# State-space stage of a graph network: where the products with B lie, and how the spread rows of B and C share PSUM

**Profile.** The page is one execution under the profiler, slowest core; times in us unless marked ns, Lnnn a source line. Parts: engine busy times, 40 slices in busy tenths (PEclk is TensorE's granted clock), DMA queues, the critical chain, the costliest instruction groups (busy, mean ns, idle before and its releaser), DMA issues. The chain is left out here.

```text
span 9318.5 us, 112711 instructions
## 1 busy us (share of the span) xinstructions
PE 5342.7 (57%) x17403; PEld 3566.6 (38%) x17404; DVE 5992.1 (64%) x11869; ACT 3369.0 (36%) x10505; POOL 5971.7 (64%) x5944
## 2 busy tenths in 40 slices
PE   0023155555576766577756655565757775577772
PEld 0011044444333332344435434444644443444441
DVE  9989344444699999666667744444356665655556
ACT  0001033332344444688852200000168886133331
POOL 4787777775688887677751157775067775177772
PEclk9999977776677777777768777777877776677775
DMA  1011133334100000445550023333045554244544
GB/s 30 1 15 33 51 104 105 105 105 87 37 11 12 11 11 7 123 133 132 132 100 20 28 83 105 104 105 81 24 113 132 132 132 101 79 131 130 130 130 93
DMA packets 396569, 744.27 MB, mean 80 GB/s; under 512 B 136784, under 2 KB 217696, under 8 KB 395808
## 3 DMA queue, kind: packets, MB, share of 16 engines
q0 software_dynamic: 254432, 564.71, 24.3%
q1 hardware_dynamic: 142016, 178.33, 6.8%
HBM read 685.83 MB, written 56.81 MB: 80 GB/s over the span
## 5 line engine op out<-in xcount | busy, mean ns | idle before, releaser
L689 POOL DMA_INDIRECT pass_g<-tab,pass_stage x3328 | 3166.6, 952 | 1187.0 <-issue 1011.6
L710 PE MATMUL pass_agg<-pass_msg,pass_oh 128*128 128x260 f32 (+2 forms) x6656 | 2525.7, 546 | 796.9 <-ACT pass_msg L659 429.1
L760 DVE TENSOR_TENSOR acc<-acc,pass_agg 128x260 f32 (+2 forms) x4160 | 1762.5, 424 | 1561.2 <-PE pass_agg L710 1138.1
L710 PEld LDWEIGHTS pass_agg<-pass_msg,pass_oh 128*128 128x128 f32 x6656 | 1717.6, 274 | 1481.9 <-ACT pass_msg L659 508.0
L659 ACT ACTIVATE pass_msg<-pass_g,pass_msg 128x64 f32<-128x64 f32 (+1 forms) x7488 | 1954.0, 351 | 10.2
L161 POOL DMA_INDIRECT by_dst<-mamba_spay,mamba_sidx x782 | 1014.8, 1298 | 255.3 <-issue 227.9
L199 POOL DMA_INDIRECT by_src<-place_spay,place_sidx x782 | 829.7, 1061 | 310.7 <-issue 237.6
L689 POOL DMA_INDIRECT pass_g<-table,pass_stage x832 | 788.9, 948 | 269.5 <-issue 253.3
L710 PE MATMUL pass_agg<-pass_g,pass_oh 128*128 128x258 f32 x1664 | 611.0, 545 | 480.6 <-DMA pass_g<-tab,pass_stage 427.0
L698 PE MATMUL pass_ed<-pass_edb,pass_ohT 128*128 x2520 | 340.9, 185 | 776.2 <-issue 677.7
L1157 PE MATMUL mamba_pY<-mamba_hC,ident 128*128 128x448 f32 x896 | 540.9, 740 | 353.7 <-DVE mamba_hC L1447 353.5
(11 more groups left out here) (317 smaller groups left out, 6550.2 us busy)
## 6 DMA issues: line engine op xcount, KB each, us to landing
pass_row<-local_rows SPq DMA_DIRECT2D x318, 256.0 KB
pass_g<-tab,pass_stage POOLq DMA_INDIRECT x3328
pass_g<-table,pass_stage POOLq DMA_INDIRECT x832
tab<-node_row SPq DMA_DIRECT2D x14, 910.0 KB, 4.6
by_src<-place_spay,place_sidx POOLq DMA_INDIRECT x782, 2.1
by_dst<-mamba_spay,mamba_sidx POOLq DMA_INDIRECT x782
node_hin<-tab SPq DMA_DIRECT2D x7, 910.0 KB
tab<-node_row SPq DMA_DIRECT2D x7, 899.5 KB, 5.2
```

Of the source, the lines that this page charges most:

```text
L689: pool.indirect_dma_start(out=g[:, k, j, 0:gw], out_offset=None, in_=table, in_offset=bass.IndirectOffsetOnAxis(ap=stage[:, k, j:j + 1], a ...
L710: pe.matmul(p_agg[j % 4][:, 0:mw], oh[:, k, j, :], msg[:, k % MD, j, 0:mw], start=True, stop=True).then_inc(agg, 1)
L760: dve.tensor_tensor(acc[:, tid, 0:mw], acc[:, tid, 0:mw], p_agg[j % 4][:, 0:mw], ALU.add).then_inc(added, 1)
```

**Timings so far.**

- time, median of 3: 9315.58 us
- time of the profiled execution: 9320.21 us
- its span: 9318.5 us
- VectorE busy in the whole span: 5992.1 us (64%)
- TensorE busy in the whole span: 5342.7 us (57%)
- first and last start of a product with B: 2456.6 and 3731.6 us
- scans (VectorE): 448, 490.0 us, 1135 ns each
- products with B (VectorE): 448, 256.4 us, 613 ns each
- products with C (VectorE): 448, 254.6 us, 609 ns each
- additions (TensorE): 896 passes, 540.9 us
- scatter (GpSimd): 782, last start 3715.5 us

**Task.**

```python
dbc = xc @ x_proj_w.T
dt = jax.nn.softplus(dbc[:, :DT_RANK] @ dt_proj_w.T + dt_proj_b)
Bm = dbc[:, DT_RANK:DT_RANK + D_STATE]
Cm = dbc[:, DT_RANK + D_STATE:]
A = -jnp.exp(A_log)
dA = jnp.exp(dt[:, :, None] * A)
dBx = (dt * xc)[:, :, None] * Bm[:, None, :]

def step(h, t):
    dA_t, dBx_t, C_t = t
    h = dA_t * h + dBx_t
    return (h, h @ C_t)
_, y = lax.scan(step, jnp.zeros((xc.shape[1], D_STATE), xs.dtype), (dA, dBx, Cm))
y = y + xc * D_param
y = y * jax.nn.silu(z)
return y @ out_proj_w.T
```

**Change tried.** The products with B (dB) lie in two banks of PSUM, one for each half, instead of in SBUF; the rows of B have one bank, and those of C one bank, instead of two each. The two spreads have semaphores of their own. TensorE now spreads B for the next state once the product with B of the present state is done, then makes the additions of the present state, then spreads C for the next state; the preparing slots come one state earlier in the loop's count, but behind the additions instead of ahead of them.

```diff
--- before.py
+++ after.py
@@ -1074,15 +1074,16 @@
         sel = st.sb("sel", [3 * BC, BC, P], BF16)
 
         dA, hC = st.sb("dA", [P, 2, KD, TS]), st.sb("hC", [P, 2, KD, TS])
-        dB, h = st.sb("dB", [P, KD, TS]), st.sb("h", [P, KD, TS])
+        h = st.sb("h", [P, KD, TS])
         last_h = st.sb("last_h", [P, KD, NSTATE])
         yT = st.sb("yT", [P, KD, TS])
         y_out = st.sb("y_out", [TR, SUB, D])
         pW = [st.ps(f"pW{i}", [P, 512]) for i in range(2)]
-        pB, pC = ([st.ps(f"p{x}{i}", [P, 512]) for i in range(2)] for x in "BC")
+        pB, pC = (st.ps(f"p{x}", [P, 512]) for x in "BC")
+        dB = [st.ps(f"dB{i}", [P, 512]) for i in range(2)]
         pY = [st.ps(f"pY{i}", [P, 512]) for i in range(2)]
-        (wts, setup, r_got, turned, projected, bc_made, dt_made, spread, dA_set, y_made, o_made, o_set, o_kept, out_free) = (
-            st.sem(x) for x in ("wts", "setup", "r_got", "turned", "projected", "bc_made", "dt_made", "spread", "dA_set",
+        (wts, setup, r_got, turned, projected, bc_made, dt_made, spread_b, spread_c, dA_set, y_made, o_made, o_set, o_kept, out_free) = (
+            st.sem(x) for x in ("wts", "setup", "r_got", "turned", "projected", "bc_made", "dt_made", "spread_b", "spread_c", "dA_set",
                                 "y_made", "o_made", "o_set", "o_kept", "out_free"))
 
         prep = Steps(st.sem("prep"), "c00 c01 c10 c11 c20 c21 c30 c31 tail xc z rest1 rest2 s s11 s9 s7 s5 s3 ln dt dtx")
@@ -1145,10 +1146,11 @@
 
             @block.tensor
             def _(pe):
-                def spread_state(g, n, par):
-
-                    for i, bank in enumerate((pB, pC)):
-                        pe.matmul(bank[n % 2][:, 0:TS], sel[:, i * NSTATE + n, :], terms[:, par, :], start=True, stop=True).then_inc(spread, 1)
+                def spread_b_of(n, par):
+                    pe.matmul(pB[:, 0:TS], sel[:, n, :], terms[:, par, :], start=True, stop=True).then_inc(spread_b, 1)
+
+                def spread_c_of(n, par):
+                    pe.matmul(pC[:, 0:TS], sel[:, NSTATE + n, :], terms[:, par, :], start=True, stop=True).then_inc(spread_c, 1)
 
                 def add_state(g, n):
 
@@ -1210,32 +1212,30 @@
                 def chunk(i, par, first, prepares):
                     for n in range(NSTATE):
                         g = step_of(i, n)
-                        ahead = n + 1 < NSTATE or prepares
+                        last = n + 1 == NSTATE
+                        ahead = not last or prepares
                         if ahead:
-
-                            if n == 0 and first:
-                                pass
-                            else:
-                                pe.wait_ge(state.sem, state_at(g - 1, "hC1"))
-                            if n + 1 == NSTATE:
+                            pe.wait_ge(state.sem, state_at(g - 1, "dB1"))
+                            if last:
                                 pe.wait_ge(acts.sem, acts.after(i + 1, "lo"))
-                                spread_state(g + 1, 0, 1 - par)
-                            else:
-                                spread_state(g + 1, n + 1, par)
+                            spread_b_of((n + 1) % NSTATE, 1 - par if last else par)
                         if n == 0 and not first:
                             output(i - 1)
+                        add_state(g, n)
+                        if ahead:
+                            spread_c_of((n + 1) % NSTATE, 1 - par if last else par)
                         if prepares:
-                            if n == 1 and not first:
+                            if n == 0 and not first:
                                 pe.wait_ge(o_set, i * 2)
-                            prepare(i + 1, 1 - par, n)
-                        add_state(g, n)
+                            prepare(i + 1, 1 - par, n + 1)
 
                 pe.wait_ge(wts, 16 * 9)
                 pe.wait_ge(setup, setups)
                 for slot in range(NSTATE):
                     prepare(0, 0, slot)
                 pe.wait_ge(acts.sem, acts.after(0, "lo"))
-                spread_state(0, 0, 0)
+                spread_b_of(0, 0)
+                spread_c_of(0, 0)
                 chunks(pe, chunk)
                 output(NT - 1)
 
@@ -1413,9 +1413,9 @@
 
                 def inputs(g, n, par):
 
-                    dve.wait_ge(spread, g * 2 + 2)
+                    dve.wait_ge(spread_b, g + 1)
                     for k in range(KD):
-                        dve.tensor_tensor(dB[:, k, :], dtx[:, par, k, :], pB[n % 2][:, 0:TS], ALU.mult).then_inc(state.sem, 1)
+                        dve.tensor_tensor(dB[k][:, 0:TS], dtx[:, par, k, :], pB[:, 0:TS], ALU.mult).then_inc(state.sem, 1)
 
                 def finish(i, par):
 
@@ -1435,16 +1435,17 @@
                         for k in range(KD):
                             dve.wait_ge(state.sem, state_at(g - 1, f"dB{k}"))
                             dve.wait_ge(dA_set, g * KD + (k + 1))
-                            dve.tensor_tensor_scan(h[:, k, :], dA[:, n % 2, k, :], dB[:, k, :], last_h[:, k, n:n + 1], ALU.mult, ALU.add
+                            dve.tensor_tensor_scan(h[:, k, :], dA[:, n % 2, k, :], dB[k][:, 0:TS], last_h[:, k, n:n + 1], ALU.mult, ALU.add
                                                    ).then_inc(state.sem, 1)
                         if n == 0 and not first:
                             finish(i - 1, 1 - par)
                         place(0)
+                        dve.wait_ge(spread_c, g + 1)
                         for k in range(KD):
                             if not (first and n < 2):
                                 dve.wait_ge(y_made, (g - 2) * KD + (k + 1))
                             dve.wait_ge(state.sem, state_at(g, f"scan{k}"))
-                            dve.tensor_tensor(hC[:, n % 2, k, :], h[:, k, :], pC[n % 2][:, 0:TS], ALU.mult).then_inc(state.sem, 1)
+                            dve.tensor_tensor(hC[:, n % 2, k, :], h[:, k, :], pC[:, 0:TS], ALU.mult).then_inc(state.sem, 1)
                         dve.tensor_copy(last_h[:, :, n], h[:, :, TS - 1]).then_inc(state.sem, 1)
                         place(1)
                         if n + 1 < NSTATE:
```

**Outcome.** The kernel now needs 0.53% more time.

The changed kernel took 9368.06 us (median of 5 runs, 9363.03 to 9370.3) against 9318.26 us for the kernel before, run beside it (5 runs, 9315.19 to 9320.04). The ratio is 1.0053, with a 95% interval of 1.0038 to 1.0067: 49.8 us slower. The profiled span is 9368.6 us, against 9318.5.

A forecast was written before the change was run, and what follows sets the result against it. VectorE was taken to bound the state-space stage. Late rows cost 1.0, 1.1 and 0.7, together 2.8 us in each of 13 chunks, 37 us, taken as 30: 9345 us, range 9310 to 9378.

The forecast's parts named there:

- The products and scans in PSUM: State-space stage: VectorE writing B's product to PSUM and scanning from it was priced by no row and taken as zero.
- The strongest way to the other side: 448 scans and 448 products in PSUM, each 60 ns shorter: 54 us would go, time 9292 us; faster had chance 0.18.
- The row of C for the second state of a chunk (state 1): Chunk start: row behind output and additions, product with C some 3.5 us late, next product with B loses 1.0 us.
- The first projection: TensorE, 3.17 us, behind the additions of state 1: the row of B for state 3 comes late, 1.1 us more.
- The products for B, C and the rank: Product for B and C, behind additions in a bare state of about 4.3 us: 5.0 against 4.3, so 0.7 us.
- The deduction of 7 us for later waits that shrink: Whole stage: of the 37 us summed over 13 chunks, 30 were taken, as some later waits shrink.

**Why the prediction was right in direction and range, and where its terms missed.**

The main cause: the change moved TensorE's short products that spread the rows of B and C behind its long ones, and VectorE, which bounds the stage, waited 92.2 us for these rows instead of 36.8. With products in PSUM and single banks kept and only TensorE's order put right (preparing product, then the row of C, then the additions), the kernel took 9305.28 us beside 9301.89 us for the kernel before on the same chip, ratio 1.0004 (0.9994 to 1.0014), and the waits were 35.5 us. With only the products put back into SBUF it stayed 50.7 us slower.

In what follows, a stretch between the products with B of two states is told as its mean over 12 chunks; each chunk does 16 states, counted from 0.

- The forecast was 9345 us, slower, in a range of 9310 to 9378; measured were 9368.06 us beside 9318.26. The reason given, rows that stand behind longer work in TensorE's queue, is what the runs show. The sum was too small: 30 us against 49.8.
- The products and scans in PSUM were taken to cost and gain nothing: right for VectorE. Scans take 1131 ns instead of 1135 and products with B 626 instead of 613, about 3 us net in the stage with the products with C, and the kernel with only the products back in SBUF was no faster. The strongest way to the other side, 60 ns less for each scan and product (54 us, and 9292 us when set against the 30 us forecast), did not come about.
- The row of C for the second state of a chunk (state 1) was to come late behind the output product, with 1.0 us lost by the next product with B: right. From the product with B of state 1 to that of state 2 it took 8.14 us on the mean, 7.14 before.
- The first projection, now ahead of the row of B for state 3, was to cost 1.1 us more: over-sized. From the product with B of state 2 to that of state 3 it took 0.45 us more. The forecast had the projection start 3.1 us after the product with C of state 1; in the trace it started 2.5 us after it (3438.83 and 3436.36 us), as the additions before it begin when the first half of that product is done (3437.03, when the second half was still running until 3437.51).
- The products for B, C and the rank, now ahead of the row of B for state 8, were to cost 0.7 us: this is the term that failed. From the product with B of state 7 to that of state 8 it took 6.62 instead of 4.27 us, 2.35 more, with 28.9 us of waits over the kernel. The additions ahead of these products were to end 1.3 us after the product with C, which leaves them about 1.67 us, as in a row at the start of a chunk, where TensorE works without a break. In the middle of a chunk they follow idle time and took 3.2 to 3.4 us in 11 of 13 chunks. For one chunk these are the stretches before, during and after them in the changed kernel, with the length, TensorE's busy time (and instructions), and the granted clock (0.50 is 1.2 GHz, 1.00 is 2.4 GHz); DMA follows:

```profile
3461.20:3464.40 3.20, 0.09 (x1) 0.99 0.02 1
3464.40:3467.60 3.20, 3.19 (x5) 0.50 0.02 1
3467.80:3471.00 3.20, 3.20 (x9) 1.00 0.03 2
```

  TensorE had been idle for 3.1 us, and the clock granted to it was at half for just the additions that the late row waits for. VectorE waited 2.08 us for the row. In two chunks the additions ran at full clock and took 1.77 us, and there the wait was 0.58 us and the stretch grew by 0.67 us, as forecast. One of them, TensorE, then VectorE:

```profile
3370.02 1.77 PE L1159 MATMUL mamba_pY<-mamba_hC,ident 128*128 128x448 f32 x4 [1.72 <-DVE mamba_hC L1448]
...
3371.82 1.67 PE L1188 MATMUL mamba_pW<-mamba_xc,mamba_xp 128*96 128x448 f32 x4
3373.42 1.68 PE L1190 MATMUL mamba_pW<-mamba_xc,mamba_xp_w 128*16 128x448 f32 x4
3375.03 0.36 PE L1150 MATMUL mamba_pB<-mamba_terms,mamba_sel 96*128 96x448 bf16 x1
...
3375.43 1.16 DVE L1418 TENSOR_TENSOR mamba_dB<-mamba_dtx,mamba_pB 128x448 f32<-128x448 f32 x2 [0.58 <-PE mamba_pB L1150]
```

  The 13 waits fall into three groups: 0.58 us (2 of them, additions at full clock), 2.04 to 2.08 us (7, additions at half clock), and 3.24 to 3.38 us (4, where part of the products for B, C and the rank was at half clock too and they took some 4.5 us instead of 3.3). So the step held wherever the clock was full, and it was the clock that the sum had wrong. The same kind of instruction must be priced by a row from the place where it will stand, with what TensorE did before it.
- Left out was the product for dt, now ahead of the row of B for state 11. It took 3.35 us in 11 of 13 chunks, at half clock, and cost 0.77 us a chunk before the product with B of state 11 and 0.26 us behind it. In the two chunks where it took 1.77 us, at full clock, it cost nothing before that product (5.05 and 5.06 us from the product with B of state 10, as in the kernel before). The sum had no term for it.
- The deduction of 7 us for later waits that shrink was right in kind and size: from state 12 to state 13 it took 0.74 us less in each chunk, 9 us in all, for ScalarE had more time.

Worked out by chunk, 2.8 us were forecast ahead of that deduction, and 4.8 came (1.00 + 0.45 + 2.35 + 0.77 + 0.26). That the total still fell inside the range is in part luck: one term too large made up for some of one too small, and the range was wide enough for the one left out.

**What to carry to other kernels.**

When a short instruction feeds the engine that bounds the stage, place it in its queue by when its reader wants it, ahead of long work whose result nobody waits for yet. Here that order alone decided over some 46 us (49.8 us slower with one order, 3.4 us with the other), with single buffers throughout. That one buffer instead of two makes the order matter more is to be expected, as no row is in stock, but no run here shows it. When a product of TensorE is moved behind another, price what it now stands behind at the granted clock of that very place: the same additions took 1.67 us in a busy stretch, and mostly 3.2 to 3.4 us in a place that follows idle time.

**What the runs showed of the hardware.**

GpSimd's scatter became faster by the placement alone. Its 782 indirect DMAs had a mean of 1298 ns before and 1082 ns in the changed kernel, 1270 with the products put back in SBUF and all else as changed, and 1081 with TensorE's order put right and the products in PSUM. The rows of the two profiles, before and after:

```profile
L161 POOL DMA_INDIRECT by_dst<-mamba_spay,mamba_sidx x782 | 1014.8, 1298 | 255.3 <-issue 227.9
```

```profile
L161 POOL DMA_INDIRECT by_dst<-mamba_spay,mamba_sidx x782 | 846.1, 1082 | 255.3 <-issue 227.9
```

Sorted by what VectorE was doing at their start, those that start during a scan took 1.64 us on the mean before (212 of them), 0.96 us in the changed kernel (274), and 1.63 us with the products back in SBUF (211); those that start during a product of one SBUF and one PSUM operand took 0.96 or 0.97 in all three. The scan reads dA and dB: with both in SBUF it holds GpSimd up, with dB in PSUM it does not, though the scan still reads its one starting value from SBUF (last_h). One of each, first of the kernel before, VectorE and GpSimd:

```profile
3355.96 2.19 DVE L1438 TENSOR_TENSOR_SCAN mamba_h<-mamba_dA,mamba_last_h,mamba_dB 128x448 f32<-128x448 f32 x2
...
3356.43 1.44 POOL L161 DMA_INDIRECT by_dst<-mamba_spay,mamba_sidx  x1 [0.31 <-issue]
```

Then of the changed kernel:

```profile
3386.57 2.17 DVE L1438 TENSOR_TENSOR_SCAN mamba_h<-mamba_dA,mamba_last_h,mamba_dB 128x448 f32<-128x448 f32 x2
...
3387.60 0.96 POOL L161 DMA_INDIRECT by_dst<-mamba_spay,mamba_sidx  x1 [0.30 <-issue]
```

The Trainium skill, in "SBUF — State Buffer", section "Who interferes with whom", states that a VectorE instruction with two SBUF inputs contends with a GpSimd instruction that reads SBUF, and one with at most one SBUF input, outside the 2-port performance modes, does not. The trace agrees for GpSimd, whose scatter reads its offsets from SBUF (mamba_sidx): 1.64 against 0.96 us. VectorE's scans did not gain: 1135 and 1131 ns.

None of this reached the time. GpSimd's last scatter started at 3715.5 us before and at 3528.1 us in the changed kernel, 187 us earlier, but the last product with B started at 3731.6 and 3784.5 us: VectorE's chain ended the stage in both.
